# Feed-forward down products three steps behind their gate-up tiles, and a reordered mixer head

## The edit

In the mixer, two parts of the second normalisation's split move behind the first silu on ScalarE, the exponentials of k behind the second step's high half, and on VectorE the k reciprocal and half of k's normalisation move behind the first two hidden products. In the first iteration one GpSimd sum gets an added wait and one part of the modulation moves from step 5 to step 1. In the feed-forward the down products run three steps behind in place of two, with slots in strict rotation over all blocks; the places of the work beside the evictions move, the sums of squares go from GpSimd to VectorE (`add_x` and `add_n` in the first block likewise), and VectorE opens a third tile after the mean square. Lines that only rename `slot(j)` to `slot(b, j)` are cut.

```diff
...
+                for j in range(FT):
+                    silu(b, j)
+                    if s2 and j == 0 and not first:
                         n_split(b - 1, 0)
                         n_split(b - 1, 1)
-                for j in range(FT):
-                    silu(b, j)
-                    if s2 and j == 1:
-                        s2_exp(b + 1)
                     if s2 and j == 5 and not (isinstance(b, int) and b == 0):
                         n_split(b - 1, 2)
                         n_split(b - 1, 3)
...
                     high(b, j)
+                    if s2 and j == 1:
+                        s2_exp(b + 1)
                     if first and j == 0:
                         sqrt(KSQ, 1)
...
+
+                    pool.wait_ge(Y_low, DT)
                     early_add_squares(KSQ, 1)
...
-            def s2_norm_k(b):
-                for c in range(DT):
+            def s2_norm_k(b, tiles=range(DT)):
+                for c in tiles:
                     times(K[:, c, :], K[:, c, :], dev(KSQ, b), k_norm)
...
-                if s2 and norm:
-                    inverse(KSQ, b + 1)
...
                     if s2:
                         n = b + 1
-                        if j == 0 and not norm:
+
+                        if j == 0:
                             inverse(KSQ, n)
-                        if j == 0:
-                            s2_norm_k(n)
-                        if j == 0 and norm:
+                        if j in (0, 1):
+                            s2_norm_k(n, range(2 * j, 2 * j + 2))
+                        if j == 1 and norm:
                             n_lower(b - 1, 0)
                             n_lower(b - 1, 1)
-                        if j == 1 and norm:
+                        if j == 2 and norm:
                             inverse(QSQ, n)
-                        if j in (1, 2):
-                            s2_norm_q(n, range(2 * j - 2, 2 * j))
+                        if j == 2:
+                            s2_norm_q(n)
                         if j == 3:
                             scan(n, K, 0, k_exp, k_run, k_carry, CUM_EPS)
...
-                    if not norm and j in (5, 6, 7):
-                        modulation(j - 3)
+                    if not norm and j in (1, 6, 7):
+                        modulation({1: 2, 6: 3, 7: 4}[j])
...
-        def slot(j):
-
-
-            return 2 if j == I_T - 1 else j % 2
-
+        def slot(b, j):
+            return (I_T * b + j) % 3
...
-            return range(4, 8) if first(b) else range(4, 5)
+            return range(4, 8) if first(b) else range(5, 6)
...
-        MIXER_RESULT = {6: 0, 7: 1, 8: 2, 9: 3}
-
-
-        ADD_X = {8: 0, 11: 1, 12: 2}
-        CENTRE = {17: 0, 18: 1, 19: 2, 20: 3}
-        SQUARE_N = {19: 0, 20: 1, 21: 2, 22: 3}
-        ADD_N = {23: 0, 24: 1, 27: 2}
-        MEAN, VARIANCE, ROOT = 16, 30, 31
-        INVERT_N = {32: 0, 33: 1, 34: 2, 35: 3}
-        SCALE_N = {36: 0, 37: 1, 40: 2, 41: 3}
-        HIGH_N = {38: 0, 39: 1, 42: 2, 43: 3}
-
+        MIXER_RESULT = {8: 0, 9: 1, 10: 2, 11: 3}
+
+
+        ADD_X = {12: 0, 13: 1, 14: 2}
+        CENTRE = {19: 0, 20: 1, 21: 2, 22: 3}
+        SQUARE_N = {21: 0, 22: 1, 23: 2, 24: 3}
+        ADD_N = {24: 0, 25: 1, 28: 2}
+        MEAN, VARIANCE, ROOT = 18, 30, 31
+        INVERT_N = {33: 0, 34: 1, 35: 2, 36: 3}
+        SCALE_N = {37: 0, 40: 1, 41: 2, 42: 3}
+        HIGH_N = {39: 0, 42: 1, 43: 2}
+
+        HIGH_N_LATE = {0: 3}
         LOW_N = {0: 0, 1: 1, 4: 2, 5: 3}
 
-        COPY_Y = {6: 0, 7: 1, 8: 2, 9: 3}
-        SQUARE_Y = {9: 0, 10: 1, 11: 2, 12: 3}
-        ADD_Y = {11: 0, 12: 1, 15: 2}
-        Y_MEAN, Y_ROOT = 18, 19
-        INVERT_Y = {20: 0, 22: 1, 23: 2, 24: 3}
-        NORM_Y = {25: 0, 28: 1, 29: 2, 32: 3}
-        RESULT = {33: 0, 36: 1, 37: 2, 40: 3}
-
-
-        OPENS = [(Y_MEAN // DT, 4), (Y_MEAN // DT, 6)]
-        OPENS_FIRST = [(VARIANCE // DT, 4), (VARIANCE // DT, 6)]
+        COPY_Y = {10: 0, 11: 1, 12: 2, 13: 3}
+        SQUARE_Y = {13: 0, 14: 1, 15: 2, 16: 3}
+        ADD_Y = {16: 0, 17: 1, 20: 2}
+        Y_MEAN, Y_ROOT = 22, 23
+        INVERT_Y = {25: 0, 26: 1, 27: 2, 28: 3}
+        NORM_Y = {29: 0, 32: 1, 33: 2, 36: 3}
+        RESULT = {37: 0, 40: 1, 41: 2, 42: 3}
+
+
+        OPENS = [(Y_MEAN // DT, 4), (Y_MEAN // DT, 6), (Y_MEAN // DT + 1, 0)]
+        OPENS_FIRST = [(VARIANCE // DT, 4), (VARIANCE // DT, 6), (VARIANCE // DT + 1, 0)]
 
...
+        def slot_free(eng, b, j):
+
+            if I_T * b + j >= 3:
+                eng.wait_ge(HH_low, I_T * b + j - 2)
...
-                    mm = nc.tensor.matmul(O[c][:], w[:, col:col + P], HH[:, slot(j), part, :],
+                    mm = nc.tensor.matmul(O[c][:], w[:, col:col + P], HH[:, slot(b, j), part, :],
...
                         if m % 2:
-                            if j >= 2:
-                                down(b, j - 2, m // 2)
+                            if j >= 3:
+                                down(b, j - 3, m // 2)
                             elif not first(b):
-                                down(b - 1, I_T - 2 + j, m // 2)
-
-            for j in (I_T - 2, I_T - 1):
+                                down(b - 1, I_T - 3 + j, m // 2)
+
+            for j in range(I_T - 3, I_T):
                 for c in range(DT):
                     down(NB - 1, j, c)
...
-                if m == 0:
-                    slot_free(act, HH_low, b, j)
+                if m == 0 or m == 2 and by_vector(b, j, 0):
+                    slot_free(act, b, j)
...
-                if j == I_T - 1:
-                    if not first(b):
-                        act.wait_ge(out_done, DT * b)
-                elif j >= 2 or not first(b):
-                    act.wait_ge(down_used, (I_T - 1) * b + j - 1)
-                nc.scalar.activation(HH[:, slot(j), 0, :], A[:, slot(j), 0, :], ACT.Copy).then_inc(HH_high, 1)
+                if I_T * b + j >= 3:
+                    b_, j_ = divmod(I_T * b + j - 3, I_T)
+                    if j_ == I_T - 1:
+                        act.wait_ge(out_done, DT * (b_ + 1))
+                    else:
+                        act.wait_ge(down_used, (I_T - 1) * b_ + j_ + 1)
+                nc.scalar.activation(HH[:, slot(b, j), 0, :], A[:, slot(b, j), 0, :], ACT.Copy).then_inc(HH_high, 1)
...
+                if b == 1 and place in HIGH_N_LATE:
+                    split(HIGH_N_LATE[place])
...
-            def add_y(b, n):
-                pool.wait_ge(y_squared, DT * b + n + 2)
-                if n:
-                    pool.wait_ge(y_sum, NSUM * b + n)
-                elif not first(b):
-                    pool.wait_ge(y_red, b)
-                nc.gpsimd.tensor_tensor(RSY[:], RSY[:] if n else SQY[:, 0, :], SQY[:, n + 1, :], ALU.add).then_inc(y_sum, 1)
...
-            def beside_first(place):
-                if place in ADD_X:
-                    add_x(ADD_X[place])
-                if place in ADD_N:
-                    add_n(ADD_N[place])
-
-            def beside(b, place):
-                if place in ADD_Y:
-                    add_y(b - 1, ADD_Y[place])
...
+            def add_y(b, n):
+                dve.wait_ge(y_squared, DT * b + n + 2)
+                if n:
+                    dve.wait_ge(y_sum, NSUM * b + n)
+                elif not first(b):
+                    dve.wait_ge(y_red, b)
+                nc.vector.tensor_tensor(RSY[:], RSY[:] if n else SQY[:, 0, :], SQY[:, n + 1, :], ALU.add).then_inc(y_sum, 1)
...
+                if m == 0:
+                    slot_free(dve, b, j)
...
+                for places, work in ((ADD_Y, add_y), (INVERT_Y, invert_y), (NORM_Y, norm_y), (RESULT, result)):
...
```

## The program it belongs to

```python
h = layernorm(x) * (1 + ca) + sa
# mixer on h
q, k, v = split(rms(h) @ w_qkv.T);  q, k = rms(q), rms(k);  w = exp(k)
y = sigmoid(q) * (cumsum(w * v) / (cumsum(w) + 1e-6))
u, g = split(y @ w_swiglu.T)                        # 2 x 2048
x = x + ga * (h + u * silu(g) @ w_out.T)
# feed-forward on the new x
h = layernorm(x) * (1 + cb) + sb
gate, up = split(h @ dequant(gate_up).T)            # 2 x 1408, a scale per group of 128
f = (silu(gate) * up) @ dequant(down).T
x = x + gb * f / sqrt(mean(f * f) + 1e-6)
```

## Where the time went without the edit

| | before |
|---|---|
| time, median of 3 runs | 1922.98 us (1922.55 to 1924.14) |
| profiled execution, its own time | 1924.64 us |
| its span | 1922.9 us |
| TensorE products (PE) busy | 1865.1 us, 97% |
| VectorE (DVE) busy | 1382.3 us, 72% |
| ScalarE (ACT) busy | 927.0 us, 48% |
| GpSimd (POOL) busy | 863.1 us, 45% |

### One profiled run, no edit

One profiled execution on the slowest core, in us unless ns is written; L12 is line 12 of the kernel. 1 busy time (PEld: TensorE's weight loads), 2 busy tenths in 40 slices (PEclk: granted clock), 3 DMA queues, 4 the chain that ended last, 5 costly groups with the idle time before them and its releaser, 6 DMA issues. The chain is left out here.

```text
span 1922.9 us, 24592 instructions
## 1 busy us (share of the span) xinstructions
PE 1865.1 (97%) x8378; PEld 830.0 (43%) x8378; DVE 1382.3 (72%) x1819; ACT 927.0 (48%) x1422; POOL 863.1 (45%) x620
## 2 busy tenths in 40 slices
PE   6999999999999999999999999999999999999997
PEld 2444444444444444444444444444344444444443
DVE  6988668676767776776877686664577667767767
ACT  6753444235334423523533441121576776776774
POOL 2755434233324423422332321221677776776775
PEclk9999999999999999999999999999999999999999
DMA  8312220210202112021111102313310111011011
GB/s 312 131 55 66 77 71 24 76 63 22 82 9 70 62 40 70 11 88 36 48 55 37 49 30 65 95 32 114 126 45 17 50 66 60 7 66 66 1 45 66
DMA packets 71406, 120.44 MB, mean 63 GB/s; under 512 B 5024, under 2 KB 33696, under 8 KB 69664
## 3 DMA queue, kind: packets, MB, share of 16 engines
q1 hardware_dynamic: 71328, 119.45, 18.5%
HBM read 80.11 MB, written 39.32 MB: 62 GB/s over the span
## 5 line engine op out<-in xcount | busy, mean ns | idle before, releaser
L739 PE MATMUL bank<-Y,wsw 128*128 128x512 f16 x3072 | 689.1, 380 | 20.0 <-ACT late L952 12.4
L739 PEld LDWEIGHTS bank<-Y,wsw 128*128 128x128 f16 x3072 | 299.1, 98 | 392.9 <-ACT late L952 15.9
L1154 POOL TENSOR_TENSOR late<-late 128x512 f16<-128x512 f32 x128 | 174.1, 1360 | 634.6 <-ACT late L960 633.8
L2162 DVE SCALAR_TENSOR_TENSOR f_A<-bank,gu_s,f_A 128x512 f32<-128x512 f32 x352 | 260.8, 743 | 150.5 <-ACT f_A L1964 147.7
L714 PE MATMUL bank<-late,wout 128*128 128x512 f16 x1536 | 352.4, 379 | 0.4 <-POOL late L1154 0.4
L2051 POOL TENSOR_TENSOR f_A<-f_A 128x512 f32<-128x512 f32 x175 | 269.3, 1539 | 152.5 <-DVE f_A L2162 152.3
L1964 ACT ACTIVATE f_A<-bank,gu_s 128x512 f32<-128x512 f32 x336 | 229.4, 685 | 141.5 <-PE bank L1894 126.3
L1856 PE MATMUL bank<-f_HH,f_down_hi 128*128 128x512 f16 x704 | 265.8, 379 | 4.2 <-POOL f_HH L2063 2.8
L1220 DVE TENSOR_TENSOR late<-late,bank 128x512 f32<-128x512 f32 x128 | 87.7, 685 | 226.9 <-PE bank L739 217.9
L952 ACT ACTIVATE late<-bank 128x512 f32<-128x512 f32 x128 | 76.4, 597 | 329.7 <-PE bank L739 313.1
L714 PEld LDWEIGHTS bank<-late,wout 128*128 128x128 f16 x1536 | 150.1, 98 | 188.9 <-issue 12.7
(11 more groups left out here) (226 smaller groups left out, 2087.9 us busy)
## 6 DMA issues: line engine op xcount, KB each, us to landing
X<-xT SPq DMA_DIRECT2D x14, 1024.0 KB, 5.9
room<-packed SPq DMA_DIRECT2D x48, 176.0 KB, 2.4
h_scratch<-X SPq DMA_DIRECT2D x8, 1024.0 KB, 4.2
f_X<-x_scratch SPq DMA_DIRECT2D x8, 1024.0 KB, 5.5
x_scratch<-X SPq DMA_DIRECT2D x28, 256.0 KB, 2.2
h_scratch<-SQ SPq DMA_DIRECT2D x28, 256.0 KB, 2.2
outT<-f_X SPq DMA_DIRECT2D x7, 1024.0 KB, 4.2
room<-wswT SPq DMA_DIRECT2D x4, 1024.0 KB, 6.5
```

Of the source, the lines that this page charges most:

```text
L739: mm = nc.tensor.matmul(out[:], wsw[:, pw, k, col:col + P], Y[:, px, k, :], start=(k == 0 and pw == 0 and px == 0), stop=(k == DT - 1 and ...
L1154: nc.gpsimd.tensor_tensor(UG[:, j % 2, 1, :], G, UG[:, j % 2, 0, :], ALU.subtract).then_inc(UG_low, 1)
L2162: nc.vector.scalar_tensor_tensor(a, EV[ev_bank(j, m, steps)][:], gu_s[:, which * I_T + j, g:g + 1], a, ALU.mult, ALU.add).then_inc(by_dve, 1)
```

## Expected

TensorE, busy 97% of the span, was taken to bound both changed stages, so only its waits could be won. Sum: 1923 - 12 - 1 - 3.5 = 1906.5 us, range 1900 to 1915.

## On the chip

New time over old: 0.9836, so faster.

The kernel after takes 1891.89 us (median of 4 runs, 1890.77 to 1892.46) against 1923.32 us before (4 runs), a ratio of 0.9836 with a 95% interval of 0.9819 to 0.9853: 31.4 us less, about twice the 16.5 us that were forecast, and below the range. The profiled execution itself took 1890.77 us, with a span of 1889.0 us (33.9 us shorter than the profiled one of before).

A forecast was written before the change was run, and what follows sets the result against it.

The forecast's parts named there:

- The heads: Mixer iteration heads: TensorE's waits go in five loop iterations and the one behind them; 13.2 us, counted as 12.
- the first iteration: Mixer's first iteration: 3.5 us of waits like those at the heads, of which 1 us was counted.
- the feed-forward: Seven feed-forward blocks, each with about 1 us that is not product: 7 us, half counted, 3.5 us.
- the two waits there: Each mixer head: TensorE waits 1.74 us for the gate bank, 0.46 us for VectorE's second hidden product; both should go.
- the deeper pipeline: Feed-forward: with three slots the down product no longer waits for its low half; shares the 3.5 us counted.
- the relief of GpSimd: Feed-forward: GpSimd loses the row sums to VectorE, which has room; shares the 3.5 us counted.
- The strongest way to the other side: Every feed-forward block: VectorE returns product banks 2 to 3 us late, leaving about 1930 us; chance of slower 0.06.
- first step and tail: Feed-forward start and end: third step without down products, last hidden tile's 0.4 us wait covered; about nothing in sum.

## Looking back

### Why the prediction was wrong

The direction was right and every wait that was named did go. The step that failed is the sum: it made 16.5 us of a gain of 31.4 us, because all three of its terms were too small and a fourth was missing. The heads were counted at 12 us and gave 15.4 to 15.7; the first iteration at 1 us and gave 4.75 to 5.3; the feed-forward at 3.5 us and gave 7.0 to 9.2; the wait added on GpSimd had no term and gave about 2.4. Half of the miss, 7.2 of 14.9 us, was gain that the prediction had read and then counted down without a measured reason (13.2 to 12, 3.5 to 1, 7 to 3.5); the other half it had not seen.

**Main cause, the heads of the mixer's iterations.** The prediction priced the two waits there at their idle times, 1.74 + 0.46 = 2.20 us in six iterations, and counted 12 us of the 13.2; in fact the sixth head has only one of the two, and the idle times sum to 12.5 us. With the old order put back in those six heads alone the kernel took 1907.57 us in place of 1891.89 us: 15.7 us, the largest part of the measured 31.4 us. The mechanism was the forecast one: ScalarE's silu now runs ahead of the split that waits for VectorE. The price was read from the wrong column. A matmul is drawn 0.38 us long, while 48 products without a stop follow each other every 0.216 us (10.37 us in all); so idle time, counted from the drawn end, hides 0.16 us of each stop. A third stop at the same place, 0.19 us, had no row at all on TensorE's products. From mark to mark the head took 21.72 us before and 19.00 us after, 2.72 us; with 1.75 us in the sixth, the heads come to 15.4 us. The Trainium skill, Perfetto Trace Analysis, in its opening note, says of judging how near a kernel is to its roofline that matmul busy time is a bad measure, because matmuls are pipelined. The trace agrees on busy time, and shows the same for the idle time between: it lacked 0.5 us of 2.7 at each head.

**The first iteration.** The prediction saw 3.5 us of like waits and counted 1 us, with no reason read for them. The reason was there: the split of a weight piece on ScalarE had to wait 9.59 us for VectorE's modulation products of step 5 (the piece is staged over their input), and the silu stood behind the split. With that one part of the modulation back at step 5 alone, the kernel took 1896.64 us, 4.75 us more, and TensorE's waits of 2.2 and 1.2 us came back. Part of the price was the clock. In the trace of the kernel before, the stretch around that stop reads (us, busy time of each engine, granted clock, DMA share, GB/s):

```profile
164.17:169.98 5.81, 3.61 (x15) 1.36 (x14) 3.27 (x4) 2.43 (x3) 2.10 (x1) 0.99 0.43 119
169.98:174.00 4.02, 4.02 (x12) 1.50 (x13) 3.97 (x3) 4.01 (x4) 1.48 (x2) 0.60 0.25 92
```

TensorE stood still for 2.2 us, and right behind the stop the granted clock was at 1.2 GHz in place of 2.4 GHz for most of 4 us. The 24 products that began then lasted 6.94 us, not 5.34 us. In the kernel after the whole stretch, from one sum to the next that both kernels have, runs at full clock and is 45.16 - 39.90 = 5.26 us shorter. The prediction had no term for the clock.

**The added wait on GpSimd**, which the prediction passed over, makes GpSimd's sum of squares begin only when the low halves of the first SwiGLU's input are made. Before, VectorE made that input beside GpSimd's sums:

```profile
105.65 1.69 DVE L1220 TENSOR_TENSOR V<-V,K 128x512 f32<-128x512 f32 x1
106.93 1.53 POOL L1115 TENSOR_TENSOR RSqk<-RSqk,SQx 128x512 f32<-128x512 f32 x1
107.26 1.75 DVE L1345 TENSOR_TENSOR Y<-V,Y 128x512 f16<-128x512 f32 x1
...
111.56 7.03 PE L739 MATMUL bank<-Y,wsw 128*128 128x512 f16 x24 [3.94 <-DVE V L1220]
```

After, VectorE has the place to itself:

```profile
103.86 0.69 DVE L1223 TENSOR_TENSOR V<-V,K 128x512 f32<-128x512 f32 x1
104.47 0.68 DVE L1348 TENSOR_TENSOR Y<-V,Y 128x512 f16<-128x512 f32 x1
106.56 1.27 POOL L1107 TENSOR_TENSOR RSqk<-SQqk 128x512 f32<-128x512 f32 x1 [2.78 <-DVE Y L1348]
107.35 5.34 PE L739 MATMUL bank<-Y,wsw 128*128 128x512 f16 x24 [3.22 <-DVE V L1223]
```

The same two products take 0.69 and 0.68 us in place of 1.69 and 1.75 us. From the first of them to the first SwiGLU product (the last line of each view) it is 111.56 - 105.65 = 5.91 us before and 107.35 - 103.86 = 3.49 us after, and 3.49 or 3.50 us in all six other profiled kernels that keep the added wait. No other line of the change works ahead of that product, so the wait is worth about 2.4 us where TensorE waits for VectorE at the start. This is read from traces; taking the wait alone away was not tried. The Trainium skill, SBUF — State Buffer, section "Who interferes with whom", says that a VectorE instruction with two SBUF inputs contends with a GpSimd instruction that reads SBUF, and that the order of issue decides which of them blocks. The trace agrees: both products have two such inputs, and a modulation product, 0.69 us long when alone, that began 0.5 us behind a GpSimd split of 4.51 us took 4.54 us and ended 0.55 us behind it.

**The feed-forward.** The prediction had two reasons, the deeper pipeline and the relief of GpSimd, and counted half of 7 us for them together; its only ground against the other half was VectorE's load. The block fell from 68.42 to 67.55 us, almost to its products (67.3 us), and the stage by 7.4 us in the two traces; with the old feed-forward under the new mixer the kernel took 9.2 us more, 7.0 us of it in the feed-forward by the traces. Neither reason alone pays much of that. All four cases under the new mixer (the three-step ones also have the new places of the work beside the evictions and the third opened tile, which no run took apart):

| | sums on GpSimd | sums on VectorE |
|---|---|---|
| two steps behind | 68.42 us a block, 1901.12 us | 68.70 us, 1902.27 us |
| three steps behind | 68.20 us at the better of two places, 1897.52 us | 67.55 us, 1891.89 us |

The depth alone gives 3.6 us at that place of the third sum and nothing at the other (68.83 us a block, 1901.71 us, where the mean square waits 0.9 us for that sum); the sums on VectorE alone give nothing. At depth two the low half of the hidden tile, which GpSimd makes, is needed at once, and a sum on VectorE makes it slower beside it (1.60 us, elsewhere 1.16 us). At depth three the low half has time, but with the sums on GpSimd its additions of the evicted halves are late for VectorE's hidden product, and VectorE returns a bank late (0.35 us a block). The strongest way to the other side that the prediction named, banks returned late by VectorE around the mean square in every block, is what happened only when the sums stayed on GpSimd. The rest, first step and tail, was about nothing, as forecast: eight blocks at 0.87 us are 7.0 of the 7.4 us.

**What stays open.** By the medians of the runs, heads 15.7, modulation 4.75 and feed-forward 9.2 us leave 1.8 us of the 31.4 us for the added wait and the first 120 us, which no run took apart. The two traces add up: of their 33.9 us, 15.4 lie in the heads, 7.4 in the feed-forward, 5.3 around the modulation and 2.4 at the added wait. The other 3.5 us can't be credited to the change. Before, the trace is 1.8 us later at the first VectorE product shown above (105.65 and 103.86 us; ahead of it both run the same code, and in the other kernels that keep the added wait it began at up to 105.45 us); and the first 24 SwiGLU products ran partly at half clock, 1.7 us longer, as in three of the seven kernels that keep the added wait. Such stretches at half clock come or not between executions: the mean granted clock of the profiled span was 0.997 after and 0.993 before, and of the four timed executions after 0.995 to 0.997. That the two traces differ by 33.9 us and the medians by 31.4 us fits this, but was not tried apart.

### What to carry to other kernels

Price a stop of TensorE from mark to mark of its stream, against the same stretch where it runs without a stop; the idle time of a row is too small by the overlap of the drawn matmuls (here 0.16 us a stop, 0.5 us of 2.7 a head). A wait that is read in the rows should be counted down only for a reason that is measured: doing it without one made half of this miss. Where an engine runs its queue in order, ask of every wait what stands behind it: here an early split, not urgent itself, kept a silu back that freed a bank. A deeper pipeline and a lighter load on its helper can each bring little alone and pay together (here 3.6 us, nothing, and 9.2 us); try the pair before either is dropped.

### What the runs showed of the hardware that was not expected

A stop of TensorE of 2.2 us in a stream that is otherwise dense was followed by half clock in both profiled executions that had it (before, the granted clock was 0.50 for the first 2.5 us behind it). It cost another 1.6 us (6.78 us from the first of 24 products to the next group, against 5.18 us). A stop of 2.0 us ahead of 72 products, the same in all eight profiled kernels, was followed by half clock in two of them (the 72 products took 17.40 us, in the others 15.71 us); the stops of 1.74 us at the heads never were (granted clock 1.00). A stop of 3.2 us at the first SwiGLU product, the same in six of the seven profiled kernels that keep the added wait, was followed by half clock in three of them and not in the others (the 24 products behind it took 7.03 us or 5.34 us).
